# A Mamba-like scan with mixture of experts: dt of one chunk by itself, B of units 0 and 1 from TensorE, half 1's silu inside units 3 to 5

**Trace summary.** One profiled execution on the slowest core, in us unless ns is written; L12 is line 12 of the kernel. 1 busy time (PEld: TensorE's weight loads), 2 busy tenths in 40 slices (PEclk: granted clock), 3 DMA queues, 4 the chain that ended last, 5 costly groups with the idle time before them and its releaser, 6 DMA issues.

```text
span 243.5 us, 3865 instructions; the slowest of 8 cores (238.1 to 243.5 us)
## 1 busy us (share of the span) xinstructions
PE 182.9 (75%) x1130; PEld 163.5 (67%) x1130; DVE 194.4 (80%) x371; ACT 154.4 (63%) x437; POOL 139.6 (57%) x154
## 2 busy tenths in 40 slices
PE   0785042553361699788999999999788699999993
PEld 0544042553251697677988788888687599999993
DVE  2468599999999998777999999999968357566665
ACT  2377899988786868465779786787609722423340
POOL 4200776889996933631977597969862014545500
PEclk9999659555578555979999999999999859999999
DMA  6308997699999999704243802620000000000000
GB/s 157 88 11 171 209 265 230 73 252 311 278 286 239 284 308 289 242 0 90 73 122 24 280 26 34 161 46 22 0 3 1 0 0 24 0 0 3 3 3 22
DMA packets 11205, 28.18 MB, mean 116 GB/s; under 512 B 3344, under 2 KB 5808, under 8 KB 11184
## 3 DMA queue, kind: packets, MB, share of 16 engines
q1 hardware_dynamic: 10576, 26.92, 41.8%
q10 hardware_dynamic: 608, 1.01, 1.8%
HBM read 27.52 MB, written 0.41 MB: 115 GB/s over the span
## 4 chain that ended last, share of the span: by engine, by line
PE 29%; POOL 20%; DVE 16%; issue 16%; DMA 11%; ACT 5%; SPq 0%; POOLq 0%; DVEq 0%; ACTq 0%
DMA Ct<-bc_rows 7%; POOL Ct L462 6%; POOL Bt L451 6%; DVE e L991 6%; PE y_sum L585 5%; PE e L642 3%; PE f L609 3%; PE y_sum L642 3%; PE f L604 3%; ACT W1H L831 3%; PE f L605 3%; POOL S L530 3%; PE f L615 2%; DMA GR<-gate_rows 2%; DMA X<-in_x 2%
## 5 line engine op out<-in xcount | busy, mean ns | idle before, releaser
L585 PE MATMUL y_sum<-Ct,y_order 128*128 128x128 f32 (+1 forms) x280 | 50.3, 343 | 39.4 <-DVE Ct L1001 39.4
L585 PEld LDWEIGHTS y_sum<-Ct,y_order 128*128 128x128 f32 x280 | 47.5, 252 | 43.2 <-DVE Ct L1001 30.5
L795 ACT ACTIVATE e<-CC,absA 128x128 f32<-128x128 f32 x217 | 65.6, 354 | 9.8 <-DVE Ct L1001 8.0
L991 DVE TENSOR_TENSOR_SCAN e<-DD,e 128x774 f32<-128x774 f32 (+1 forms) x34 | 63.6, 1870 | 0.3
L462 POOL TENSOR_TENSOR Ct<-Ct,IV 128x384 f32<-128x384 f32 (+1 forms) x40 | 42.1, 1054 | 17.8 <-ACT IV L809 16.3
L451 POOL TENSOR_TENSOR Bt<-Bt,U 128x384 f32<-128x384 f32 (+1 forms) x39 | 41.4, 1064 | 15.2 <-DMA Bt<-bc_rows 15.2
L615 PE MATMUL f<-h2T,WE 128*128 128x256 f32 x144 | 37.9, 386 | 0.0
L520 POOL TENSOR_TENSOR W1L<-WE,W1H 128x512 fp32r<-128x512 f32 x16 | 20.5, 1283 | 26.4 <-DVE HID L1091 19.8
L867 ACT ACTIVATE S<-f,WE 128x256 f32<-128x256 f32 x36 | 15.1, 470 | 29.4 <-PE f L609 29.4
L809 ACT ACTIVATE IV<-CC,negA 128x256 f32<-128x256 f32 x64 | 28.9, 496 | 0.5 <-ACT gT L849 0.5
L642 PE MATMUL y_sum<-WE,HID 128*128 128x128 f32 x208 | 27.9, 277 | 0.7 <-DVE HID L1086 0.5
(11 more groups left out here) (209 smaller groups left out, 304.3 us busy)
## 6 DMA issues: line engine op xcount, KB each, us to landing
WE<-in_wexp SPq DMA_DIRECT2D x18, 386.0 KB, 15.1
Bt<-bc_rows SPq DMA_DIRECT2D x6, 768.0 KB, 8.1
Ct<-bc_rows SPq DMA_DIRECT2D x6, 768.0 KB, 11.9
Bt<-bc_rows SPq DMA_DIRECT2D x4, 896.0 KB, 14.1
Ct<-bc_rows SPq DMA_DIRECT2D x4, 896.0 KB, 14.8
GR<-gate_rows SPq DMA_DIRECT2D x12, 128.0 KB, 3.5
GR<-gate_rows ACTq DMA_DIRECT2D x1, 512.0 KB, 4.7
cs<-in_consts SPq DMA_DIRECT2D x1, 336.0 KB, 3.9
```

The source lines that it names most:

```text
L585: last = mm(YSA[:, cols], y_order[:, :], Ct[step % CRING][:, j * TB + cols.start:j * TB + cols.stop], start=first and j == 0, stop=False, ...
L795: last = A(eb(i)[:, j * SEG + 1:(j + 1) * SEG].rearrange("p (t w) -> p t w", w=2), c, ACT.Exp, scale=absA[:, n0 + j:n0 + j + 1])
L991: own(V.tensor_tensor_scan(e, DD[i % 2][:, 0:n * SEG], e, 0.0, ALU.subtract, ALU.min))
```

**Starting point.**

| | before |
|---|---|
| time, median of 3 runs | 243.26 us (242.48 to 244.68) |
| the profiled execution's own time | 245.28 us |
| its span, slowest core | 243.5 us |
| VectorE busy | 194.4 us (80%) |
| TensorE busy | 182.9 us (75%) |
| ScalarE busy | 154.4 us (63%) |
| GpSimd busy | 139.6 us (57%) |
| VectorE, scans (L991), 34 recorded | 63.6 us, mean 1870 ns |

**Task.**

```python
h = layernorm(x) * (1 + ca) + sa
xc, z = split(h @ in_proj_w.T + in_proj_b)
xs = silu(depthwise_conv(xc, K=4) + conv_b)
Bm, Cm = xs @ B_w.T + B_b, xs @ C_w.T + C_b
dt = clip(softplus(xs @ dt_w.T + dt_b), 0.001, 0.2)
# per time step, for each of D channels and N states
state = clip(state * exp(dt * A) + dt * B * x, -10, 10)
y = einsum('bn,bdn->bd', C, state)
out = layernorm((y * silu(z)) @ out_w.T + out_b + h) * ln_g + ln_beta
x = x + ga * out
h = layernorm(x) * (1 + cb) + sb
x = x + gb * (sum_over_experts(gate_e * expert_e(h)) + shared(h))
```

**Modification.** dt of half 0 is made in two pieces, chunk 0 and chunks 1 to 3, each with its own softplus and sums. The raw B rows of units 0 and 1 are broadcast by TensorE from the stored rows `BC` (formerly of unit 0 alone, from the weights), and VectorE multiplies both by u; unit 0's is done ahead of the list, unit 1's at the head of unit 1. Product 0 moves from ahead of scan 2 to behind it. The silu of half 1 leaves the start: it is x * exp(min(x, 0) - ln(1 + exp(-|x|))), with GpSimd's first step and the first exp in unit 3 (`xs`), the ln in unit 4 (`xl`), a VectorE step in unit 4 (`xm`), the second exp and GpSimd's product in unit 5 (`xr`). B, C and dt of half 1 (`steps`) move from ahead of the list to unit 6, its softplus from unit 6 to 8, and what follows from it by one or two units.

```diff
@@ -95,17 +95,19 @@
         x = experts
         out = []
         if u < HALF:
-            out += [("d", u), ("seed", u)]
+            out += [("ub", 1)] * (u == 1) + [("d", u), ("seed", u)]
         else:
             if x is not None:
                 out += [("hid", x)] + [("h11", x + 1)] * (x + 1 < NE)
             out += [("seed", u)]
         if u == 1:
             out += [("ub", 2), ("ub", 3)]
-        elif u != 2 and u + 1 < NU:
+        elif u not in (0, 2) and u + 1 < NU:
             out += [("ub", u + 1)]
+        if u > 2:
+            out += [("prod", u - 1)]
         if u > 1:
-            out += [("prod", 0 if u == 2 else u - 1), ("wc", u)]
+            out += [("wc", u)]
         out += sums(u)
         if x is not None and not last:
             out += [("second", x)]
@@ -130,7 +132,7 @@
                                                              AHEAD + (n - AHEAD) * k // (KC - 1)))]
         out += [("scan", u)]
         if u == 2:
-            out += [("prod", 1)]
+            out += [("prod", 0), ("prod", 1)]
         if k == KC - 1 and u < HALF:
             out += [("save", u)]
         return out + list(late)
@@ -151,11 +153,13 @@
         low = DEDICATED + LOWS + e - LOW_FROM
         return out + [("lo", low)] * (DEDICATED + LOWS <= low < NE)
 
-    items = [("exp", 0), ("ub", 0), ("steps", 1), ("exp", 1), ("ratios", 0)]
+    items = [("exp", 0), ("ub", 0), ("exp", 1), ("ratios", 0), ("inv", (0, 0))]
     w = EARLY_W
     for u in range(HALF):
-        beside = {0: [("inv", (0, j)) for j in range(SIZES[0])] + [("inv", (1, j)) for j in range(AHEAD)], 4: [("store_rows", 1), ("load_bias", 0)], 6: [("soft", 1)],
-                  7: [("clip", 1)], 8: [("mods", 0), ("sums", 1)], 9: [("guards", 0), ("centre", 1)], 10: [("bias", 0), ("ratios", 1)], 11: [("u", 1)], 12: [("brows", 0)],
+        beside = {0: [("inv", (0, j)) for j in range(1, SIZES[0])] + [("inv", (1, j)) for j in range(AHEAD)], 3: [("xs", 1)],
+                  4: [("load_bias", 0), ("xl", 1), ("xm", 1)], 5: [("xr", 1)], 6: [("steps", 1)], 7: [("store_rows", 1)],
+                  8: [("soft", 1), ("mods", 0)], 9: [("clip", 1), ("guards", 0)], 10: [("bias", 0), ("sums", 1)], 11: [("centre", 1)],
+                  12: [("brows", 0), ("ratios", 1), ("u", 1)],
                   14: [("bias_low", 0)], 16: [("res", 0)], 17: [("seeds", 0)]}.get(u, [])
         if u >= 4 and w < NE:
             beside = beside + [("load_w", w)]
@@ -275,9 +279,10 @@
         F = [F0, F12[:, 0:512], F12[:, 512:1024]]
         HT_PS, XC_PS, Z_PS = F[0], [F[1], F[2]], YSA
         MOD_PS, MODR_PS, MODC_PS = EB[0][:, 0:512], F[0], F[0][:, 2 * D:2 * D + 2]
-        DT_PS = [EB[1][:, 0:TB], YSA[:, 0:TB]]
-        BC_PS = [EB[1][:, 512:512 + TB], YSA[:, TB:2 * TB]]
-        B0_PS = F[1][:, 0:SIZES[0] * CHUNK]
+        DT0_PS = F[0][:, 0:CHUNK]
+        DT_PS = [EB[1][:, 0:TB], F[0][:, 0:TB]]
+        BC_PS = [EB[1][:, 512:512 + TB], F[0][:, TB:2 * TB]]
+        B_PS = [F[1][:, 0:SIZES[0] * CHUNK], F[2][:, 0:SIZES[0] * CHUNK]]
         XC_PARTS = [slice(0, TB + 2 * KW), slice(TB + 2 * KW, T)]
         O_PS = [F[0], EB[0][:, 0:512]]
         H2_PS = [F[1], EB[1][:, 0:512]]
...
@@ -442,9 +447,9 @@
             gp.tensor_tensor(bsel[:, :], cst("ident")[:, 0:NBIAS], cst("ident")[:, LOW:KB], ALU.add
                              ).then_inc(s("bsel_ready"), 1)
             for what, i in items:
-                if what == "ub" and i:
+                if what == "ub" and i > 1:
                     step, k, b, n0, n = where(i)
-                    pool.wait_ge(s("u_ready"), b + 1)
+                    pool.wait_ge(s("u_ready"), b + 2)
                     pool.wait_ge(b_loaded[step % BRING], 16 * (step // BRING + 1))
                     r = chunk(Bt[step % BRING], n, k)
                     u = U[:, b * TB + k * CHUNK:b * TB + (k + 1) * CHUNK]
@@ -465,15 +470,23 @@
                     pool.wait_ge(s("saved"), NG - 1 + i)
                     pool.wait_ge(s("r_ready"), 2)
                     gp.tensor_tensor(SC[:, a:z], SC[:, a:z], R[1][:, a:z], ALU.mult).then_inc(s("seed_ready"), 1)
+                elif what == "xs":
+                    pool.wait_ge(s("conv_done"), i + 1)
+                    own(gp.tensor_scalar(om[:, :], blk(XS, i), 0.0, -2.0, ALU.max, ALU.mult))
+                    own.wait()
+                    gp.tensor_tensor(om[:, :], om[:, :], blk(XS, i), ALU.add).then_inc(s("xl_ready"), 1)
+                elif what == "xr":
+                    pool.wait_ge(s("xr_ready"), 1)
+                    gp.tensor_tensor(blk(XS, i), blk(XS, i), om[:, :], ALU.mult).then_inc(s("xs_ready"), 1)
                 elif what == "clip":
-                    pool.wait_ge(s("dtl_ready"), i + 1)
+                    pool.wait_ge(s("dtl_ready"), i + 2)
                     gp.tensor_scalar(blk(DT, i), blk(DT, i), 0.001, 0.2, ALU.max, ALU.min).then_inc(s("clipped"), 1)
                 elif what == "centre":
                     m = CHUNK // 2 - 1
                     pool.wait_ge(s("c0_ready"), 1)
                     c, c0 = (blk(t, i).rearrange("p (k t) -> p k t", k=KC) for t in (CC, C0))
                     gp.tensor_tensor(c, c0, c0[:, :, m:m + 1].broadcast_to([P, KC, CHUNK]), ALU.subtract).then_inc(s("c_ready"), 1)
-                    pool.wait_ge(s("c_ready"), i + 1)
+                    pool.wait_ge(s("c_ready"), i + 2)
                     own(gp.tensor_tensor(kap[:, i * KC:i * KC + 1], CC[:, i * TB - 1:i * TB], c0[:, 0:1, m], ALU.add))
                     own.wait()
                     gp.tensor_tensor(kap[:, i * KC + 1:(i + 1) * KC], c[:, 0:KC - 1, CHUNK - 1], c0[:, 1:KC, m], ALU.add
@@ -551,32 +564,24 @@
             mm(Z_PS[:, :], cst("win")[:, D:2 * D], hT[:, :], start=True, stop=True).then_inc(s("inp_ps"), 1)
             pe.wait_ge(s("ld_c1"), 16)
 
-            def steps(b):
-                pe.wait_ge(s("xs_ready"), b + 1)
-                if b:
-                    pe.wait_ge(s("z_ready"), 1)
+            def rows_ps(b):
                 cols = blk(XS, b)
                 mm(BC_PS[b][0:N, :], cst("wb")[:, 0:N], cols, start=True, stop=True)
                 mm(BC_PS[b][N:2 * N, :], cst("wc")[:, 0:N], cols, start=True, stop=True).then_inc(s("bc_ps"), 1)
-                mm(DT_PS[b], cst("wdt"), cols, start=True, stop=True).then_inc(s("dt_ps"), 1)
-
-            steps(0)
+
+            pe.wait_ge(s("xs_ready"), 1)
+            pe.wait_ge(s("hT_ready"), 3)
+            mm(DT0_PS, cst("wdt"), XS[:, 0:CHUNK], start=True, stop=True).then_inc(s("dt_ps"), 1)
+            rows_ps(0)
+            mm(DT_PS[0][:, CHUNK:TB], cst("wdt"), XS[:, CHUNK:TB], start=True, stop=True).then_inc(s("dt_ps"), 1)
             pe.wait_ge(s("xc_ready"), 2)
-            n = SIZES[0]
-            mm(B0_PS, col(B_B).broadcast_to([P, P]), ident[:, 0:n].unsqueeze(2).broadcast_to([P, n, CHUNK]), start=True,
-               stop=False, skip_group_check=True)
-            for j in range(n):
-                last = mm(B0_PS[:, j * CHUNK:(j + 1) * CHUNK], cst("wb")[:, j:j + 1].broadcast_to([P, P]), XS[:, 0:CHUNK],
-                          start=False, stop=j == n - 1, skip_group_check=True)
-            last.then_inc(s("b0_ps"), 1)
-            steps(1)
-            pe.wait_ge(s("ld_m2"), 16)
-            pe.wait_ge(s("hT_ready"), 3)
-            for m, src in enumerate((3, 4)):
-                mm(MODC_PS[:, m:m + 1], wmod_sb[:, src * D:(src + 1) * D], sct[:, 0:1], start=True, stop=True)
-            for m, src in enumerate((2, 5)):
-                last = mm(MODR_PS[:, m * D:(m + 1) * D], sct[:, :], wmod_sb[:, src * D:(src + 1) * D], start=True, stop=True)
-            last.then_inc(s("modr_ps"), 1)
+            pe.wait_ge(s("bc_ready"), 1)
+            for u in range(2):
+                for j in range(SIZES[0]):
+                    last = mm(B_PS[u][:, j * CHUNK:(j + 1) * CHUNK], ident[0:2 * N, j:j + 1].broadcast_to([2 * N, P]),
+                              BC[:, u * CHUNK:(u + 1) * CHUNK], start=j == 0, stop=j == SIZES[0] - 1, skip_group_check=True)
+                last.then_inc(s("b0_ps"), 1)
+            pe.wait_ge(s("z_ready"), 1)
             pe.wait_ge(s("order_ready"), 1)
 
             def y_sum(step, states, cols, first):
@@ -649,14 +654,25 @@
                     step, states, k0, k1 = i
                     pe.wait_ge(s("prod_done"), KC * step + k1)
                     new = step % NG == 0 and k0 == 0
-                    if step == 0 and new:
-                        pe.wait_ge(s("dtv_ready"), 2)
-                        pe.wait_ge(s("bc_ready"), 2)
-                    elif new:
+                    if new and step:
                         pe.wait_ge(s("yg_done"), 1)
                     last = y_sum(step, states, slice(k0 * CHUNK, k1 * CHUNK), new)
                     if k1 == KC and states[-1] == SIZES[step % NG] - 1:
                         last.then_inc(s("ysum_done"), 1)
+                elif what == "steps":
+                    pe.wait_ge(s("dtv_ready"), 1)
```

(157 more changed lines are left out.)

**Effect.** Change in run time: +4.1%.

The changed kernel takes 253.92 us (median of 4 runs, 252.55 to 256.89) against 243.8 us for the kernel before on the same chip; the ratio is 1.0408, 95% interval 1.0362 to 1.0455. It is slower by some 10 us. Each ratio leaves out executions in which the cores of one die showed a lower granted clock and took longer, here the one of 256.89 us.

The account below looks back on a forecast made before the run. VectorE was taken to set the order in half 0, one scan about every 3.25 us, with ScalarE hardly looser. The sum was 243.3 + 4.6 + 1.8 + 0.95 - 0.5 = 250.1 us; predicted 250.0 us, range 246.8 to 252.2.

Parts of the forecast that it names:

- The direction: Whole kernel: slower by over 1%, chance 0.90; within 1% 0.06, faster by over 1% 0.04.
- both waits: Half 0, VectorE: a wait for `xl` in unit 4 (scan 4 4.6 us later) and about 1.8 us in unit 6.
- the second wait: Unit 6: VectorE's `steps` waits about 1.8 us for TensorE, GpSimd's `xr`, ScalarE's `xr`, unit 7's exponentials and product 4.
- The quick start: Start of half 0: scans 0, 1, 2 about 1.5, 2.5, 3.8 us earlier; scan 3 keeps only some 0.5 us.
- VectorE waits in unit 4 for the ln behind the exponentials of unit 6: Unit 4: `xm` waits for `xl`, ready near 41.4 us, so scan 4 starts near 41.9 instead of 37.28, 4.6 us later.
- the sum: In unit 4, scan 4's 4.6 us lateness; later, the whole kernel: 243.3 + 4.6 + 1.8 + 0.95 - 0.5 = 250.1 us.
- 1.4 us from the first matmul to the B and C rows: Unit 6: time TensorE's B, C and dt of half 1 take to the B/C rows, within VectorE's wait of about 1.8 us.
- Less guard stall in units 10 and 11 gives back some 0.5 us.: Units 10 and 11: shorter guard stalls, entered as -0.5 us.
- B, C and dt of half 1 add 0.95 us in unit 6: Unit 6: VectorE does there the 0.95 us of work that stood ahead of scan 0, entered as +0.95 us.
- Nothing later absorbs a late VectorE: After unit 6, to the end: no later slack takes up the lateness; scan 6 was forecast 7.3 us late.

**Why the prediction was wrong.**

The main cause of the 10 us is two places in which VectorE, which sets the pace of half 0, must wait in the middle of its list: 3.92 us ahead of `xm` in unit 4 and 3.89 us ahead of B, C and dt of half 1 in unit 6, together 7.8 us. With `xm` (VectorE's step of half 1's silu) alone put into unit 5 the kernel took 250.31 us in place of 253.92. With half 1's silu back at the start it took 248.52 us (1.0196 times the kernel before), and with TensorE's matmuls of half 1 put ahead of its sums as well 245.44 us, 1.0041 times it (95% interval 1.0000 to 1.0081), where the whole change was at 1.0408. That nearly closes the gap.

The forecast was 250.0 us in a range of 246.8 to 252.2; the time is 253.92. The direction and both waits were forecast, but the second wait was sized at less than half, with what stands ahead of it in TensorE's queue left out. Step by step:

- The quick start keeps little, since the exponentials of unit 3 wait for product 0 and that for the C rows. Right. Scans 0, 1 and 2 start 1.75, 2.68 and 3.99 us earlier (forecast 1.5, 2.5 and 3.8), scan 3 only 0.89 (forecast 0.5). That the C rows set the pace there is read from the trace; no run moved them. It fits that, with half 1's convolution and silu put back at the start, scan 0 started 1.46 us later and scan 3 only 0.46.
- VectorE waits in unit 4 for the ln behind the exponentials of unit 6. Right in the mechanism: the wait is 3.92 us, and scan 4 is 4.33 us late (forecast 4.6). That the sum came so close is in part luck. It left about 0.5 us for `xm` between the end of the ln and scan 4, and `xm` took 1.28; the wait came out shorter by about as much.
- VectorE then stands "about 1.8 us" in unit 6. This is the step that failed: it stood 3.89 us. The forecast followed the silu (ScalarE, GpSimd, TensorE) and left out that TensorE walks the same list. In unit 6 its sums, which wait for product 5, stand ahead of B, C and dt of half 1. So from the end of product 5 come 1.6 us of sums and 2.2 us of matmuls, while VectorE waits. The forecast also took 1.4 us from the first matmul to the B and C rows, from the start of the kernel before, where TensorE's granted clock was 1.00 (2.4 GHz). Here it is 2.26 us (48.63 to 50.89) at a granted clock of 0.52 (1.2 GHz for most of it), after 24 us at 0.50 in which TensorE was busy 6.8 us. With `xm` put into unit 5 and B, C and dt into unit 7, where the clock was 1.00 again, it took 1.40 us. The forecast's 1.8 us thus was some 0.4 of silu chain and 1.4 of matmuls; measured were 0.04, 1.6 of sums and 2.26. With the silu at the start and no chain at all the wait was still 3.74 us. With TensorE's order mended and the chain kept (`xm` in unit 5) it was 1.76 us; that this is close to the 1.8 forecast is chance, since it is 2.27 us of matmuls that start 0.50 us ahead of VectorE's arrival. With neither it was gone. Either cause alone keeps VectorE waiting. The 2.1 us by which this step was short are the larger part of the 3.1 us by which the sum was (6.85 forecast, 9.96 measured to the end in the median of the cores); the rest is GpSimd's two places below, less what a cheaper time scan gave back. What the low clock cost was not tested by itself.
- "Less guard stall in units 10 and 11 gives back some 0.5 us." Wrong in sign. From scan 10 to 11 it takes 4.50 us, before 4.05. By the trace GpSimd now has the clip of dt (1.07 us) ahead of the guards, the six passes that prepare the gates `ga` and `gb` and stand ahead of its B and C products; no run moved it away. The same crowding made unit 14 late by 1.1 us (4.85 against 3.75 us from scan 13 to 14), which was not in the sum. With `xm` in unit 5, B, C and dt in unit 7 and GpSimd's `u` of half 1 moved on to unit 16 that interval was 3.52 us; with the first or the second of these moves alone it was 4.87 and 4.86.
- B, C and dt of half 1 add 0.95 us in unit 6. Right, but the time scan of half 1's sums, moved from unit 8 to 10, got cheaper (1.33 to 0.68 us), which the sum had as no change; it gave back 0.6 us.
- Nothing later absorbs a late VectorE. Right: it is 9.98 us late at scan 14 and 9.96 us at the end.

The parts, in the median of the cores: -0.89 up to scan 3, +5.22 up to scan 4 (3.92 idle, 1.28 for `xm`), +4.75 from scan 5 to 6 (3.89 idle, the rest VectorE's passes for B, C and dt), -1.25 from 6 to 8 and +0.61 from 8 to 10 (the moved time scan), +0.45 and +1.10 for the two places of GpSimd, together +9.99.

**What to carry to other kernels.**

Where all engines walk one list in order, an entry costs the pace setter what stands ahead of it on the engine that feeds it, not what the entry itself takes: 0.4 us of ln cost 3.9 us behind one unit's exponentials, and matmuls whose input was long there cost 3.7 us, 1.4 of sums that wait for the pace setter's own last product and 2.3 of their own. So for each new wait write down the whole queue of the engine that answers it, and put the producer a unit ahead of its consumer on that engine, ahead of anything that waits for the consumer. When two causes of a wait end at the same moment, taking away one can show next to nothing (3.74 us of wait without the silu's chain, 3.89 with it); take both away, and each alone.

**What the runs showed of the hardware.**

`xm`, a pass of VectorE over 128x256 with both inputs in SBUF, took 1.28 us on every core (1.28 to 1.29), where the like passes of the convolution took 0.48. It began at 39.17 us, 0.13 us after the start of GpSimd's tensor-tensor of 1.13 us, and ended 0.28 us after that did (40.45 against 40.17). In all runs that have it, it ran beside that GpSimd pass, so none shows it alone. In the kernel before the time scan of half 1's sums shows it from both sides: it started behind a GpSimd pass and took 1.33 us, and GpSimd's next pass, which came while it ran, took 1.52 us in place of 1.13:

```profile
50.23 1.13 POOL L462 TENSOR_TENSOR Ct<-Ct,IV 128x448 f32<-128x448 f32 x1 [1.04 <-ACT IV L809]
50.59 1.33 DVE L1006 TENSOR_TENSOR_SCAN C<-cs,DT 128x256 f32<-128x256 f32 x1
...
51.33 1.52 POOL L451 TENSOR_TENSOR Bt<-Bt,U 128x448 f32<-128x448 f32 x1
```

The Trainium skill, "SBUF — State Buffer", section "Who interferes with whom", says that a VectorE instruction with two SBUF inputs contends with a GpSimd instruction that reads SBUF, that the contention is over an exclusive lock, and that the order of issue decides which of the two blocks. The three passes agree with it: each time the one that started later took longer, VectorE's `xm` 1.28 us, its time scan 1.33 in place of 0.68, GpSimd's pass 1.52 in place of 1.13. In the changed kernel, though, the same time scan started 0.28 us into a tensor-scalar of GpSimd and took its 0.68 us, on all eight cores:

```profile
64.69 0.86 POOL L504 TENSOR_SCALAR sgn<-sgn 128x256 f32<-128x256 f32 x1
...
64.97 0.68 DVE L1043 TENSOR_TENSOR_SCAN C<-cs,DT 128x256 f32<-128x256 f32 x1
```

So not every GpSimd pass that reads SBUF was seen to hold it up; here the measurement goes before the page.
